# A four-layer network on one core: value and output projections issued in halves on other steps, and semaphores cleared by ranges

### What does this kernel compute?

```python
# layer 0, attention (16 heads of 32), then an MLP of width 2048
qkv = (xin @ Wqkv.T + qkv_bias).reshape(Bs, Lx, 3, H, D)
...
qn = q / jnp.maximum(jnp.linalg.norm(q, axis=-1, keepdims=True), 1e-12) * sm
kn = k / jnp.maximum(jnp.linalg.norm(k, axis=-1, keepdims=True), 1e-12)
scores = jnp.einsum('bhqd,bhkd->bhqk', qn, kn) + attn_bias
p = jax.nn.softmax(scores, axis=-1)
o = jnp.einsum('bhqk,bhkd->bhqd', p, v)
return o.transpose(...).reshape(Bs, Lx, Cx) @ Wproj.T + bproj
...
x = x + attn(_ln(x) * (scale1 + 1.0) + shift1) * gamma1
x = x + (h @ Wfc2.T + bfc2) * gamma2
# layer 1: 16 query heads, 4 key heads from a latent of 128, a window of 64 and every 64th key
...
attn = jax.nn.softmax(scores, axis=-1)
y = jnp.einsum('bhts,bhsd->bhtd', attn, v_exp)
out = y.transpose(0, 2, 1, 3).reshape(B, T, C) @ Wo.T
return x + out
```

### What was edited?

In layer 0 a v job becomes one token tile (12 matmuls) instead of two; two such halves fill one bank one after the other on two steps, and ScalarE copies after the second. They now stand on steps 5 to 8 (heads' group 1), 32 to 35 (group 2), 37 to 40 (group 3) and 53 to 56 (group 0 of the next batch). The proj jobs of layer 0 get steps of their own in place of the pattern 2, 4, 6, 9. In layers 0 and 1 an output projection is split into two halves of 6 matmuls that accumulate in the same bank, on steps 9, 10 and then 17 to 22; in layer 2 both halves stay on one step (12 to 15). The bank of a first half is held until its second half, and the job between takes the other bank. The statistics for the next layer start at step 14 of the last batch in layers 0 and 1 (12 and 10 before), each after a drain. A scope clears its semaphores by one instruction for each run of neighbouring numbers.

```diff
@@ -69,14 +69,21 @@
         self.sems.append(self.ctx.enter_context(self.nc.semaphore(f"{self.tag}_{name}")))
         return self.sems[-1]
 
+    def runs(self):
+
+
+        nums = sorted(s.num for s in self.sems)
+        firsts = [n for n in nums if n - 1 not in nums]
+        return [(n, next(m for m in range(n, nums[-1] + 2) if m not in nums)) for n in firsts]
+
     def close(self):
 
 
         with self.nc.Block() as block:
             @block.sync
             def _(sp):
-                for s in self.sems:
-                    sp.sem_clear(s)
+                for first, after in self.runs():
+                    sp.sem_clear(range(first, after))
 
 
 def rsqrt_guess(v, y, x, a, it, magic=0x5F3759DF):
@@ -591,13 +598,17 @@
         EARLY = -(-o_wo // WCH)
         STACK_AT = (10, 11, 13, 14) if is0 else (10, 12, 13, 14)
 
-        usual = {2: 0, 4: 1, 6: 2, 9: 3}
-        PROJ_AT = {(0, s): 2 * NT + t for s, t in usual.items()}
-        PROJ_AT.update({(NG - 1, s): 2 * NT + t for s, t in usual.items()})
-        PROJ_AT.update({(NG - 2, 10): 2 * NT, (NG - 2, 11): 2 * NT + 1, (NG - 1, 0): NT + 2, (NG - 1, 1): NT + 3})
-        V_AT = (7, 8)
+
+
+        PROJ_AT = {n: (hg, t) for hg, at in ((2, (0, 2, 4, 11)), (3, (23, 24, 26, 27)), (4, (42, 43, 48, 49)),
+                                             (5, (50, 51, 52, 57))) for t, n in enumerate(at)}
+        V_AT = {n: (hg, t) for hg, at in ((1, (5, 6, 7, 8)), (2, (32, 33, 34, 35)), (3, (37, 38, 39, 40)),
+                                          (4, (53, 54, 55, 56))) for t, n in enumerate(at)}
         MOD_AT = (20, 22, 36, 38)
-        OUT_AT = (9, 10, 11, 20) if is0 else (12, 13, 14, 15)
+
+        OUT_AT = (((9, 10), (17, 18), (19, 20), (21, 22)) if not is2 else
+                  ((12, 12), (13, 13), (14, 14), (15, 15)))
+        LAST_OUT = OUT_AT[-1][1]
         NRAW = NT if is0 else NT + 3 if is1 else NT + 2
         NSMALL = 1 if is0 else 4 if is1 else 2
@@ -612,7 +623,7 @@
         FIRST_TILE = (B - 1) * NT if is2 else NT
         FIRST_AT = NT * NT + 1 if is2 else 2
         LAST_TILE = (B - 1) * NT
-        LAST_AT = 12 if is0 else 10 if is1 else 9
+        LAST_AT = 9 if is2 else 14
 
         def norm_step(n, more):
@@ -643,12 +654,10 @@
             if hg < NG:
 
 
-                if is0:
-                    g, x = divmod(PROJ_AT.get((hg if hg >= NG - 2 else 0, s), -1), NT)
-                    if g >= 0 and (more or hg + g < NG):
-                        todo.append(("proj", hg + g, x))
-                if is0 and (more or hg + 1 < NG) and s in V_AT:
-                    todo.append(("v", hg + 1, V_AT.index(s)))
+                if is0 and n in PROJ_AT and (more or PROJ_AT[n][0] < NG):
+                    todo.append(("proj", *PROJ_AT[n]))
+                if is0 and n in V_AT and (more or V_AT[n][0] < NG):
+                    todo.append(("v", *V_AT[n]))
 
                 if not is0 and more and hg == NG - 1:
                     if 0 <= s - PROJ0 < NT:
@@ -665,8 +674,9 @@
                 todo.append(("norm", 0, NORM_T.index(norm_step(n, more))))
             if more and is1 and hg == NG - 2 and s == NORM0 + NT + 2:
                 todo.append(("ck", 0, 0))
-            if not first and n in OUT_AT or n - NTILE in OUT_AT:
-                todo.append(("out", 0, OUT_AT.index(n % NTILE)))
+            for x, at in enumerate(half for tile in OUT_AT for half in tile):
+                if not first and n == at or n - NTILE == at:
+                    todo.append(("out", 0, x))
             if hg < NG and (more or hg < NG - 1):
                 if not is0 and s == GS - 5:
                     todo += [("k", hg + 1, i) for i in range(L.nks)]
@@ -678,18 +688,36 @@
 
         START = (([] if PRE else [("norm", 0, t) for t in range(NT)]) + [("proj", 0, t) for t in range(NT)]
                  + ([("ck", 0, 0)] if is1 else [])
-                 + ([("v", 0, 0), ("v", 0, 1)] + [("proj", 1, t) for t in range(NT)] if is0 else
+                 + ([("v", 0, t) for t in range(NT)] + [("proj", 1, t) for t in range(NT)] if is0 else
                     [("kv", 0, 0), ("kv", 0, 1)] + ([("far", 0, 0)] if is1 else []))
                  + ([] if is0 else [("k", 0, i) for i in range(L.nks)]))
         for j in range(4):
             START += [("q", 0, j), ("k", 0, j)] if is0 else [("q", 0, j)]
 
+        def second(job):
+
+
+            return job[0] in ("v", "out") and job[2] % 2 == 1
+
+        def with_banks(todo, last=1, held=None):
+
+
+            out = []
+            for job in todo:
+                if second(job):
+                    last, held = held, None
+                else:
+                    last = 1 - (last if held is None else held)
+                    held = last if job[0] in ("v", "out") else held
+                out.append((job, last))
+            return out, last, held
+
         def banked(first, more, last):
 
-            n_, out = 0, []
-            for n in range(NTILE + (OUT_AT[-1] + 2 if last else 0)):
-                out.append([(job, (n_ + i) % 2) for i, job in enumerate(jobs(n, first, more))])
-                n_ += len(out[-1])
+            bank, held, out = 1, None, []
+            for n in range(NTILE + (LAST_OUT + 2 if last else 0)):
+                todo, bank, held = with_banks(jobs(n, first, more), bank, held)
+                out.append(todo)
             return out
 
         def steps(first, more):
@@ -815,32 +843,34 @@
                                            r[:, o_kv + P:o_kv + 2 * P], start=(m == 0), stop=(m == 2))
                     mm.then_inc(proj_done, 1)
 
-                def project_v(hg, i, ps):
-
-                    for n, t in enumerate((2 * i, 2 * i + 1)):
-                        mm = product(ps, n * P, P, t, lambda w, k: w3(w, hg % NG * GW, 384, k)[:, 256:])
-                    mm.then_inc(v_mm, 1)
+                def project_v(hg, t, ps):
+
+                    mm = product(ps, t % 2 * P, P, t, lambda w, k: w3(w, hg % NG * GW, 384, k)[:, 256:])
+                    if t % 2 == 1:
+                        mm.then_inc(v_mm, 1)
 
                 def head_transposes(src, ps, done):
                     for t in range(NT):
                         mm = pe.transpose(ps[0:SW, t * P:(t + 1) * P].bitcast(F32R), src[:, t, :], R.identr[:])
                     mm.then_inc(done, 1)
 
-                def out_projection(bo, t, ps):
+                def out_projection(bo, x, ps):
+                    t, half = divmod(x, 2)
                     pe.wait_ge(ol_done, NG * NO * (bo + 1))
-                    if t == 0:
+                    if x == 0:
                         pe.wait_ge(w_lo, NPIECES)
-                    for k in range(NK):
+                    for k in range(2 * half, 2 * half + 2):
                         for i, (l, r) in enumerate(passes(oTh, oTl, wh, wl)):
                             mm = pe.matmul(ps[:], l[:, k, t * P:(t + 1) * P], w3(r, o_wo, C, k),
                                            start=(k == 0 and i == 0), stop=(k == NK - 1 and i == 2))
-                    mm.then_inc(out_mm, 1)
+                    if half:
+                        mm.then_inc(out_mm, 1)
 
                 def run(job, i, b, bn, bo):
 
                     kind, hg, x = job
                     g = b * NG + hg
-                    for w in freed[i]:
+                    for w in () if second(job) else freed[i]:
                         pe.wait_ge(*w)
                     if kind == "norm":
                         norm_transposes(bn, x, psA[i])
@@ -863,7 +893,7 @@
                         freed[i] = [(raw_done, NRAW * (g if is0 else bn) + (x + 1))]
                     elif kind == "v":
                         project_v(hg, x, psA[i])
-                        freed[i] = [(v_done, 2 * g + (x + 1))]
+                        freed[i] = [(v_done, 2 * g + (x // 2 + 1))]
                     elif kind == "kv":
                         project_kv(bn, x, psA[i])
                         freed[i] = [(raw_done, NRAW * bn + (NT + x + 1))]
@@ -883,7 +913,7 @@
                         freed[i] = [(qT_done, 4 * g + (x + 1))]
                     else:
                         out_projection(bo, x, psA[i])
-                        freed[i] = [(out_done, NT * bo + (x + 1))]
+                        freed[i] = [(out_done, NT * bo + (x // 2 + 1))]
 
                 def scores(b, n, first):
                     u, j = divmod(n, 4)
@@ -1064,9 +1094,9 @@
                         act.activation(ckh[:], psA[i][:], ACT.Copy).then_inc(ckh_done, 1)
                     elif kind == "proj":
                         raw_copy(b, hg, x, psA[i], start)
-                    elif kind == "v":
-                        act.wait_ge(v_mm, 2 * g + (x + 1))
-                        act.activation(V[:, hg % VS, 2 * x:2 * x + 2, :],
+                    elif kind == "v" and second(job):
+                        act.wait_ge(v_mm, 2 * g + (x // 2 + 1))
+                        act.activation(V[:, hg % VS, x - 1:x + 1, :],
```

(13 more changed lines are left out.)

### Where does the old version spend its time?

How to read it: one execution, slowest core, us unless ns; L and a number is a source line. 1 busy time by engine, 2 the same in 40 slices (tenths; PEclk the granted TensorE clock), 3 DMA queues, 4 the chain that set the end, 5 groups by cost and what they waited for, 6 DMA issues and landing times. The chain is left out here.

```text
span 2804.2 us, 47282 instructions
## 1 busy us (share of the span) xinstructions
PE 2407.7 (86%) x15672; PEld 1952.3 (70%) x15672; DVE 1560.3 (56%) x4470; ACT 1279.6 (46%) x3188; POOL 902.2 (32%) x988
## 2 busy tenths in 40 slices
PE   6888888897699999588788768889899999996776
PEld 4777777786487888466565557777688888885565
DVE  5867767776553434565556466557543333334866
ACT  3666766767321111377665656566531111102443
POOL 0333343423476667123222213223211211211321
PEclk8889999998899999778778679999999999997898
DMA  6000000000110100210000010000100000001000
GB/s 253 1 2 2 9 2 9 2 9 16 61 46 16 44 2 0 74 61 2 2 1 1 1 42 1 1 0 1 46 23 23 23 23 22 0 0 49 8 23 31
DMA packets 17096, 65.29 MB, mean 23 GB/s; under 512 B 3293, under 2 KB 4061, under 8 KB 12277
## 3 DMA queue, kind: packets, MB, share of 16 engines
q1 hardware_dynamic: 16884, 62.70, 6.2%
HBM read 57.42 MB, written 5.28 MB: 22 GB/s over the span
## 5 line engine op out<-in xcount | busy, mean ns | idle before, releaser
L1948 POOL TENSOR_TENSOR l2m_hidl<-l2m_hid,l2m_hidh 128x512 fp32r<-128x512 f32 x64 | 101.0, 1578 | 449.2 <-DVE l2m_hidh L1918 449.2
L1093 ACT ACTIVATE l0a_prob<-l0a_prob,l0a_nmin 128x512 f32<-128x512 f32 x256 | 185.5, 726 | 120.5 <-DVE l0a_nmin L1375 120.0
L1813 ACT ACTIVATE l2m_gate<-l2m_psG 128x512 f32<-128x512 f32 x64 | 38.3, 599 | 437.5 <-PE l2m_psU L1744 436.7
L1570 POOL TENSOR_TENSOR l0a_prob<-l0a_prob,l0a_rinv 128x512 f32<-128x512 f32 x64 | 66.9, 1046 | 483.2 <-DVE l0a_rinv L1382 483.2
L1913 DVE TENSOR_TENSOR l2m_hid<-l2m_gate,l2m_psU 128x512 f32<-128x512 f32 x64 | 44.0, 688 | 282.3 <-ACT l2m_gate L1813 282.3
L1105 ACT ACTIVATE l0a_PT<-l0a_psT 128x512 f32<-128x512 f32 x256 | 152.0, 597 | 55.0 <-PE l0a_psO L946 35.0
L1375 DVE CUSTOM_DVE_ANT_0 l0a_prob<-l0a_psS,l0a_mask 128x512 f32<-128x512 f32 x256 | 175.4, 689 | 1.9 <-PE l0a_psS L904 1.4
L1968 POOL TENSOR_TENSOR res_X<-res_X,l0m_share 128x512 f32<-128x512 f32 x128 | 162.9, 1300 | 24.5 <-DVE l0m_share L1902 23.3
L925 PE MATMUL l0a_psT<-res_ident,l0a_prob 128*128 128x128 f32 x1024 | 165.4, 287 | 3.6 <-ACT l0a_PT L1105 3.3
L780 PE MATMUL l0a_psA<-res_l0a_wh,res_hTh 128*128 128x128 f32 (+1 forms) x512 | 156.0, 305 | 12.7 <-PEq L75 6.7
L1817 ACT ACTIVATE l0m_hid<-l0m_psG,l0m_b1c 128x512 f32<-128x512 f32 x64 | 43.9, 690 | 266.6 <-PE l0m_psG L1744 266.6
(11 more groups left out here) (410 smaller groups left out, 7678.7 us busy)
## 6 DMA issues: line engine op xcount, KB each, us to landing
res_l2m_stage<-in_l2m_w SPq DMA_DIRECT2D x8, 1536.0 KB, 6.5
res_l0m_stage<-in_l0m_w SPq DMA_DIRECT2D x8, 1024.0 KB, 4.8
cond_w<-in_wmod SPq DMA_DIRECT2D x6, 1024.0 KB, 15.8
res_X<-in_x SPq DMA_DIRECT2D x4, 1024.0 KB, 14.2
l1a_wmod<-in_wmod SPq DMA_DIRECT2D x4, 1024.0 KB, 5.8
out<-res_X SPq DMA_DIRECT2D x16, 256.0 KB, 2.0
l_stage<-in_l_w SPq DMA_DIRECT2D x3, 1024.0 KB, 6.9
cond_stage<-in_l0a_w SPq DMA_DIRECT2D x3, 768.0 KB, 13.3
```

The source lines that it names most:

```text
L1093: act.activation(prob[:, n % NP, 0:w], src[:, 0:w], ACT.Exp, bias=nmin[:, n % NP:n % NP + 1], scale=-1.0, accum_out=ssum[:, n % NP:n % NP ...
L1570: op = pool.tensor_tensor(x, x, r.to_broadcast([P, w]), ALU.mult)
L1948: pool.tensor_tensor(hidl[:, s % 2, m, :], hid[:, m, :], f32(hidh[:, s % 2, m, :]), ALU.subtract).then_inc(hl_done, 1)
```

### What were the times without the change?

| what | value |
|---|---|
| device time, median of three | 2793.87 us |
| device time of the profiled execution | 2805.94 us |
| its span | 2804.2 us |
| granted clock, mean | 0.908 |
| PE busy | 2407.7 us (86%) |
| VectorE, ScalarE, GpSimd busy | 56%, 46%, 32% |
| attention of layer 0 | about 60 to 730 us |
| its MLP | 734 to about 1140 us |
| attention of layer 1 | from about 1140 us |

### What did the forecast say?

The prediction took TensorE, busy about 86% of the span, to bound the kernel where the change acts. Layer 0's layout, layer 1 and the clears summed to 13 + 3 + 9 = 25 us off 2793.87, about 2769 us, between 2735 and 2795.

### Did it help?

Run time went down by 1.8%.

The kernel after takes 2746.88 us (median of four runs, 2744.37 to 2748.78), against 2793.91 us for the kernel before in the same comparison. The medians lie 47 us apart, 1.7%. The ratio that the comparison gives is 0.9819, with a 95% interval of 0.9801 to 0.9838; that is 1.8%, or 51 us of 2793.91. The gain is therefore 47 to 51 us, by which of the two one reads. The profiled execution has a span of 2746.4 us and a mean granted clock of 0.915 (before 2804.2 us and 0.908).

A forecast was written before the change was run, and what follows sets the result against it.

The forecast's parts named there:

- The direction: Whole kernel: faster by over 0.3% with chance 0.82, within 0.3% with 0.12, slower with 0.06.
- The clears: Ends of layers and smaller scopes: two thirds of a 3.36 us gap is clears; about 9 us saved over all scopes.
- Layer 0's layout: Layer 0's attention: a third of the scores' wait and a small part of the head transposes' wait go, about 13 us.
- Where the gain would come from: Layer 0's attention: product work leaves steps holding several jobs (7 to 11 of a group), giving other engines' queues an even pace.
- Layer 1: Output projection leaves the q jobs' steps, but ScalarE's copies of transposed probabilities, the largest wait, stay: about 3 us saved.
- The way to the other side: Held banks make some 60 jobs wait 0.7 us more, costing 42 us: about 2827 us; chance of slower 0.06.

### Why was the prediction right in its direction and half its size?

**Main cause.** The largest part of the gain, and the one that the forecast had too small, is the new place of the projections in layer 0's attention. There TensorE stood some 3.3 us in each of the four batches, 13.1 us in all, while VectorE computed inverse square roots ahead of the next maxima, on steps that held no projection for TensorE; and behind each of these stalls the clock went to the lower of its two levels, for 20.5 us in the first and the fourth batch and for 3.4 us in the others. With the value projection of one head group moved into these steps, and nothing else changed, the kernel took 0.9938 of the time before (0.9917 to 0.9959), 17.4 us less. With all value and query/key projections of layer 0 in their new places, still whole, the ratio went from 0.994 to 0.9859, 23 us. The clears by ranges alone give 13.1 us (ratio 0.9953, 0.9937 to 0.997), the halving 5 to 11, and the new places of the output projections 4 by the ratios, in layer 1, and about 11 where they alone were put back. The steps from 1 over 0.9953, 0.994 and 0.9859 to 0.9819 add up to the whole gain by construction, so their sum is no proof; each is loose by 5 to 9 us.

**The direction** was right, and that the change would be clear of noise. The measured gain, 47 us by the medians and 51 by the ratio, is about twice the 25 us forecast; the time of 2746.88 us lay inside the range from 2735 to 2795 us.

**The clears: right.** The prediction took two thirds of the 3.36 us between VectorE's last instruction and the MLP's first matmul for clears, 9 us over all scopes. In the traces the gap falls to 0.75 us, the clears from 11.96 to 0.64 us, and the kernel with this edit alone is 13.1 us faster (8 to 18). It was a little low: of the 3.36 us the clears, 39 of them, had 2.69, four fifths and not two thirds.

**Layer 0's layout: right in kind, mis-sized, and this is the step that failed.** The prediction gave it 13 us, from a third of the scores' wait for VectorE (32.1 us) and a small part of the head transposes' wait (27.2 us). The first wait fell to 12.5 us, by 61%, the second to 24.4. All idle time of TensorE in this stage fell by 16.4 us (92.6 to 76.2), near enough to 13. But the stage became 32.3 us shorter. The rest goes with a term that the sum put at nothing, the clock: the time at the lower level fell from 108 to 79 us, and 29 us at half the clock cost up to 14.5 us. 16.4 and 14.5 make 30.9 of the 32.3 us. In all eight traces the stage has 100 to 111 us at the lower level where the four stalls stand, and 79 to 88 where they are filled. A term for the clock was to be had from the profile before: its row of granted clock has 8s in slices of the attention, and each of them is 70 us long.

That the clock counts, and not the standing alone, was shown by adding work. The kernel before, with 36 useless matmuls a batch on the steps before the stall (16.4 us of work in all at the full clock), took 0.9979 of the time before (0.9965 to 0.9994). Standing went down by 9.4 us and the time at the lower level from 108 to 88 us, worth up to 10 us: 16.4 - 9.4 - 10 is 3.0 us less, where the stage showed 4.9 less. Standing alone would have left the stage 7.0 us longer. The mean granted clock of all executions agrees: 0.912 with the useless work, 0.907 before.

The Trainium skill, page "TensorE: Matmul & The Clock Gate", section "Part 1: The HAM clock gate", puts it that "the default state is throttled, and activity releases the throttle". The trace agrees: the granted clock knows two levels, 1.2 and 2.4 GHz, and the stretch of 20.5 us at the lower one in the first batch begins behind 7.4 us in which TensorE was busy for 3.69.

**Where the gain would come from: wrong.** The prediction spoke of steps 7 to 11 of a group, which hold several jobs, and of an even pace for the neighbours. With two of the three output tiles taken out of steps 9 to 11 and the other projections left, layer 0's attention took 684.9 us, against 682.7 with the range clears alone: nothing. There the first head group of a batch, from its first scores to those of the next group, took 40.0 us where it had taken 45.3, and the second took 43.2 where it had taken 37.7 (means of batches 2 to 4): the work had only changed groups. In the kernel after the first group takes 37.3 us and the second 39.2, since the second group's own value projection went on to the steps with the stall. What counts is where the displaced work ends up. The gain shows in the group that gives work away, its cause lies in the group that takes it.

**Layer 1: mis-sized too.** The prediction held 3 us, since ScalarE's copies of the probabilities, the largest wait there, stay. That wait fell from 32.7 to 25.4 us, and with the output projection put back on the steps of the q jobs the kernel took 0.986 (0.9832 to 0.9889) against 0.9819, 11 us, and layer 1 was 10.8 us longer in the trace. These two ratios are from two comparisons and their intervals overlap; that the effect is real rests on eight traces, 464.0 to 466.7 us with the projection on steps 12 to 15 and 454.1 to 458.2 with it spread. What it consists of is open. Between the kernel after and the one with the projection put back TensorE's idle time is the same (80.0 and 80.4 us) and the time at the lower level is 210 and 230 us, which points to the clock. From before to after, 9.7 us, it is first of all idle time, 85.3 to 80.0 us, and the lower level gives up only 6 us (216 to 210), worth 3.

**The way to the other side** didn't come about. Held banks were to add 0.7 us to some 60 jobs. The waits of the value and query/key products for ScalarE's copies, the ones that a held bank would lengthen, rose in the attention by some 5 us in all (for the raw copies from 4.5 to 6.5, for the q copies from 1.3 to 4.0), and the first of the two stood at 6.4 us with the range clears alone, where no bank is held. And undoing the halving made the kernel slower, 0.9859 against 0.9819, with TensorE's idle time in layer 0 up from 76.2 to 83.0 us. By the ratios that is about 11 us, to be held loosely, as they are from two comparisons.

### What carries over to other kernels?

Look for the steps on which the bounding engine stands and ask what work of other steps could stand there, rather than only at the steps that are overfull; a displaced job pays off at the end of the chain of displacements. On TensorE add to each such standing what the granted clock loses behind it, read from the windows at either level: in layer 0's attention here that was up to 14.5 us on top of 16.4, to the point where useless matmuls made the kernel faster. Between stages, count the semaphore clears, which stand on everybody's path.

### What did the runs show of the hardware that I had not expected?

- Useless work can pay. 144 matmuls more, 16.4 us of work, gave 5.9 us less (2 to 10 by the interval).
- One semaphore clear costs about 0.07 us on the path (39 of them in 2.69 us at the end of layer 0's attention). A clear of a whole range is one instruction and takes no longer than 0.1 us.
- VectorE's small operations are three to more than five times as long beside GpSimd. The same product over 128x32 (L92) takes 0.59 us at 320.30, while GpSimd scales probabilities, and 0.19 us at 323.13, when it is done. In layer 0's attention of the kernel before it runs 48 times: the 12 times beside GpSimd's scaling take 0.59 to 0.60 us each, the other 36 at most 0.19. The operation before it (L86) takes 1.01 or 1.02 us in 12 cases beside GpSimd and 0.18 in 4 without. The four operations from L86 to L96 so have 2.8 us in the stall where by the shorter lengths they would have 0.75, about 2 of its 3.3 us; it is unchanged after (0.60 at 304.72). The Trainium skill, page "GPSIMD Engine Reference", section "1. Specifications", says that GpSimd's interfaces to SBUF are shared with VectorE, with contention for VectorE's instructions in a two-port mode or with two SBUF inputs; L92 and L94 agree with it. No run here changed it, so the cause is read from the overlap in time and not shown.
